# Turned rows for the feed-forward: blocks turned on VectorE and carried through DRAM, in place of transposes on TensorE

## The diff under test

VectorE turns 32x32 blocks of `x_nat` of layer 1's graphs 0, 1, 2 and 4 to 7 (`turn_blocks`). Four DMAs for each graph write the blocks to a DRAM tensor `x_again` at their turned places, in pieces of 128 bytes; one DMA (or three, for the second group) reads them back turned. Graph 3 is still turned by TensorE, with 3 transposes. ScalarE and VectorE split from SBUF instead of PSUM. The load of w13 moves from step 10 to step 14, as its staging area now holds the first group's turned x.

```diff
--- before.py
+++ after.py
@@ -76,6 +76,9 @@
 HELD_AFTER = {TURN_STEP: [0], TURN_STEP + 1: [2], TURN_STEP + 2: [4]}
 HELD = 5
 
+TURNED = [n for n in range(N, STEPS) if n % G < G - 1 or n // G == PHASES - 1]
+BLOCK_NO = {n: i for i, n in enumerate(TURNED)}
+
 EXPS_FIRST = [4 if n < 2 else 8 for n in range(STEPS)]
 
 GATE = [[5, 0, 6, 1, 7, 2, 8, 3, 9, 4, 10, 11], list(range(FC))]
@@ -91,6 +94,11 @@
 def out_parts(n):
 
     return [slice(0, D)] if n < N - 1 else [slice(0, D // 2), slice(D // 2, D)]
+
+
+def stores_of(n):
+
+    return sum(m <= n and m % G == n % G for m in TURNED)
 
 
 def at_least(eng, sem, value):
@@ -117,6 +125,8 @@
 def build(nc, x, x_turned, adj_in, q0, k0, v0, bv0, o0, bo0, q1, bq1, k1, bk1, v1, bv1, o1, bo1,
           w1, b1, w2, b2, alpha1, gamma1, alpha2, gamma2, out):
     x1 = nc.dram_tensor("x1", x.shape, F32, kind="Internal").ap()
+
+    x_again = nc.dram_tensor("x_again", [STEPS, D, P], F32, kind="Internal").ap()
 
     layers = [Layer(12, D), Layer(8, D // 8)]
     layer0, layer1 = layers
@@ -208,6 +218,29 @@
         w2_extra = sb("w2_extra", [P, 2, 2, D], F32R)
 
 
+        early_x = stage[:, 2, :, :]
+        late_x = [scores[:, 0:4, :].rearrange("p h k -> p (h k)"), scores[:, 4:8, :].rearrange("p h k -> p (h k)"),
+                  probs[:, 0, 0:4, :].rearrange("p h k -> p (h k)")]
+
+        def blocks_at(n):
+
+            if n < N:
+                return squares[:, :]
+            if n < N + G:
+                heads = (pT, scores)[n % 2][:, 8:11, :]
+            else:
+                heads = (pT[:, 0:3, :], pT[:, 3:6, :], probs[:, 1, 0:3, :], probs[:, 1, 3:6, :])[n % G]
+            return heads.rearrange("p h k -> p (h k)")
+
+        def early_cols(a):
+            return xT[:, a, :, 0:(G - 1) * P]
+
+        def last_cols(a):
+            return xT[:, a, :, (G - 1) * P:TOK]
+
+        def last_turned(b):
+            return b[:, 0:D].rearrange("p (c k) -> p c k", c=DC)
+
         held = [adj[:, 0:G, :].rearrange("p g k -> p (g k)")] + [
             buf.rearrange("p h k -> p (h k)") for buf in
             (pT[:, 8:12, :], scores[:, 8:12, :], probs[:, 0, 8:12, :], probs[:, 1, 8:12, :])]
@@ -224,7 +257,7 @@
         j_bank = bank[:, SB:SB + JB, :]
         o_bank = bank[:, 7, :]
 
-        turn_bank = [[j_bank[:, c, :] for c in range(DC)], [o_bank, s_bank[:, 3, :], j_bank[:, 0, :]]]
+        turn_bank = j_bank[:, 0, :]
 
         f_banks = [j_bank[:, i, :] for i in range(JB)] + [s_bank[:, 3, :]]
         F_AT = [k % JB if k < 2 * JB else (k + 1) % 4 for k in range(GROUPS * FC)]
@@ -269,6 +302,10 @@
         fin_ready = sem("fin_ready")
         x1_stored = sem("x1_stored")
 
+        blocks_made = sem("blocks_made")
+        blocks_stored = [sem(f"blocks_stored{g}") for g in range(G)]
+        early_loaded = [sem(f"early_loaded{ph}") for ph in range(PHASES)]
+        early_high = sem("early_high")
         turned = sem("turned")
         xT_free = sem("xT_free")
         hT_high = sem("hT_high")
@@ -350,7 +387,7 @@
                  "w13": (j_ready, last_use("Q", 3)), "w20": (j_ready, last_use("V", 3)), "w21": (op_ready, STEPS),
                  "w22": (op_ready, STEPS), "w24": (f_ready, FC), "w25": (f_ready, FC + PIECE)}
         LOAD_AT = {1: ["K1"], 2: ["Q1"], 3: ["V1"], 4: ["O1"], 6: ["w10"], 7: ["w11"], 9: ["w12"],
-                   10: ["w13"], 11: ["w20"], 12: ["w23"], 14: ["w21"], 15: ["w22"]}
+                   11: ["w20"], 12: ["w23"], 14: ["w21", "w13"], 15: ["w22"]}
         SPLIT_AT = {2: ["K1"], 3: ["Q1"], 4: ["V1"], 5: ["O1"], 7: ["w10"], 9: ["w11"], 10: ["w12"],
                     13: ["w20"], 14: ["w23"], 15: ["w13"]}
         PROJ_W = [{"K": 0, "Q": 1, "V": 2, "O": 3}, {"K": 4, "Q": 0, "V": 1}]
@@ -401,6 +438,35 @@
             def store_x1(n):
                 sp.wait_ge(fin_ready, n + 1)
                 sp.dma_start(x1[n], x_nat[:, n, :]).then_inc(x1_stored, 16)
+
+            def store_blocks(n):
+
+                sp.wait_ge(blocks_made, BLOCK_NO[n] + 1)
+                places = x_again[n].rearrange("(e b) (i a) -> i b e a", b=32, a=32)
+                for i in range(P // 32):
+                    sp.dma_start(places[i], blocks_at(n)[32 * i:32 * (i + 1), :].rearrange("b (e a) -> b e a", a=32)).then_inc(blocks_stored[n % G], 16)
+
+            def load_turned(n):
+
+                ph, cols = n // G, slice((n % G) * P, (n % G + 1) * P)
+                sp.wait_ge(blocks_stored[n % G], 64 * stores_of(n))
+                src = x_again[n].rearrange("(c p) k -> p c k", p=P)
+                if n < N + G:
+                    sp.dma_start(early_x[:, :, cols], src).then_inc(early_loaded[ph], 16)
+                else:
+                    for c in range(DC):
+                        sp.dma_start(late_x[c][:, cols], src[:, c, :]).then_inc(early_loaded[ph], 16)
+
+            def move_x(n):
+
+                store_blocks(n)
+                if n == TURNED[0]:
+                    sp.wait_ge(w_low, W_NO["V0"])
+                elif n == G:
+                    wait_emptied(sp, ("X", GROUPS, 0))
+                elif n == N:
+                    wait_emptied(sp, ("X", GROUPS + 1, 0))
+                load_turned(n)
 
             for c in range(DC):
                 sp.dma_start(tokens[0][:, c, :], tokens_v[0, :, c, :]).then_inc(tokens_loaded[c], 16)
@@ -432,7 +498,11 @@
 
                     wait_emptied(sp, *all_of("V", PHASES - 1))
                     load_vector("b2_b", b2, 2)
+                if n - 2 in TURNED and n - 2 < N + G:
+                    move_x(n - 2)
                 for name in LOAD_AT.get(n, []):
+                    if name == "w13":
+                        sp.wait_ge(hT_low, 1)
                     load_w(name)
                 if 2 <= n < N + 2:
                     store_x1(n - 2)
@@ -444,6 +514,10 @@
                 sp.dma_start(x1_back[g], x1[g]).then_inc(x1_loaded[g], 16)
             load_w("w24")
             load_w("w25")
+            for n in range(N + G, STEPS):
+                store_blocks(n)
+            for n in range(N + G, STEPS):
+                load_turned(n)
             for n in range(N):
                 if n >= 1 and n + G - 1 < N:
                     g = (n + G - 1) % G
@@ -577,14 +651,12 @@
                                    start=k == 0, stop=k == len(todo) - 1)
                 mm.then_inc(op_ready, 1)
 
-            def turn_h(t, c):
-                pe.wait_ge(fin_ready, N + G * (t + 1))
+            def turn_h():
+                pe.wait_ge(fin_ready, N + G)
 
                 wait_emptied(pe, *all_of("V", PHASES - 1))
-                if t == 1:
-                    pe.wait_ge(y_ready, STEPS)
-                for g in range(G):
-                    mm = pe.transpose(turn_bank[t][c][:, g * P:(g + 1) * P], x_nat[:, t * G + g, c * P:(c + 1) * P], ident[:, :])
+                for c in range(DC):
+                    mm = pe.transpose(turn_bank[:, c * P:(c + 1) * P], x_nat[:, G - 1, c * P:(c + 1) * P], ident[:, :])
                 mm.then_inc(turned, 1)
 
             def first(t, m):
@@ -606,7 +678,7 @@
                 for i, (c, a, b) in enumerate(todo):
                     if (a, b) == PARTS[0]:
 
-                        pe.wait_ge(hT_low, t * DC + c + 1)
+                        pe.wait_ge(hT_low, 1 if t == 0 else c + 2)
                     mm = pe.matmul(f_banks[F_AT[k]], w[:, a, c, (m % PIECE) * P:(m % PIECE + 1) * P], xT[:, b, c, :],
                                    start=i == 0, stop=i == len(todo) - 1)
                 mm.then_inc(f_ready, 1)
@@ -649,8 +721,7 @@
                 for use in MIDDLE[n]:
                     project(*use)
                 if n == TURN_STEP:
-                    for c in range(DC):
-                        turn_h(0, c)
+                    turn_h()
                 for m in HELD_EARLY.get(n, []):
                     first(0, m)
                 if n > 0:
@@ -670,8 +741,6 @@
             second(0, 0)
             second(0, 1)
             second(0, 2)
-            for c in range(DC):
-                turn_h(1, c)
             second(0, 3)
             for m in range(FC):
                 first(1, m)
@@ -743,16 +812,28 @@
                 act.activation(oT[:, HIGH, :, :].rearrange("p c k -> p (c k)"), o_bank[:, 0:D],
                                ACT.Copy).then_inc(o_high_done, 1)
 
-            def high_h(t, c):
-                act.wait_ge(turned, t * DC + c + 1)
-                if t == 1:
-
-                    act.wait_ge(xT_free, 1)
-                act.activation(xT[:, HIGH, c, :], turn_bank[t][c], ACT.Copy).then_inc(hT_high, 1)
+            def high_early(ph, last_use_of_xT):
+
+                act.wait_ge(early_loaded[ph], 16 * (G - 1))
+                act.wait_ge(j_ready, USE_NO[last_use_of_xT] + 1)
+                act.activation(early_cols(HIGH), early_x, ACT.Copy).then_inc(early_high, 1)
+
+            def high_first_h():
+                high_early(GROUPS, ("V", PHASES - 1, G - 1))
+                act.wait_ge(turned, 1)
```

(55 more changed lines are left out.)

## The program it belongs to

```python
# layer 0: graph attention, 12 heads of 32, then LayerNorm
x = layernorm(x + attention0(x, adj))
# layer 1: attention with 8 heads of 48, RMSNorm, feed-forward (384 -> 1536 -> 384), RMSNorm
h = rmsnorm(x + attention1(x, adj), alpha1, gamma1)
ff = silu(h @ w1 + b1) @ w2 + b2
y = rmsnorm(h + ff, alpha2, gamma2)
x = layernorm(x + y)
```

## The kernel as it stood

| what | value |
|---|---|
| time, median of 3 | 274.33 us |
| the profiled execution: time, span | 274.4 us, 272.5 us |
| busy share: TensorE, VectorE, ScalarE, GpSimd | 95%, 66%, 58%, 56% |
| chain that ended last: TensorE | 95% |
| all DMA packets | 17,102, 20.58 MB; 3,376 under 512 bytes |
| mean granted TensorE clock, cores 0 to 7 | 0.990 to 0.996 |

### Profiler output for the unedited kernel

How to read it: one execution, slowest core, us unless ns; L and a number is a source line. 1 busy time by engine, 2 the same in 40 slices (tenths; PEclk the granted TensorE clock), 3 DMA queues, 4 the chain that set the end, 5 groups by cost and what they waited for, 6 DMA issues and landing times.

```text
span 272.5 us, 6095 instructions; the slowest of 8 cores (270.9 to 272.5 us)
## 1 busy us (share of the span) xinstructions
PE 259.5 (95%) x2080; PEld 228.7 (84%) x2080; DVE 180.6 (66%) x608; ACT 158.7 (58%) x480; POOL 151.8 (56%) x182
## 2 busy tenths in 40 slices
PE   1999999999999999999999999999999999999990
PEld 1789887899888799888899888788999988899980
DVE  2448977999997967737685664588564664326664
ACT  3447977998899678484855985698100267530000
POOL 1005655687767785678779779549931436003331
PEclk9999999999999999999999999999999999999996
DMA  6989654004513320600013003505011012000011
GB/s 126 245 222 267 118 143 149 2 1 120 147 8 111 125 49 32 188 17 4 2 34 116 29 1 89 124 23 169 5 58 60 11 47 61 0 0 2 30 49 37
DMA packets 17102, 20.58 MB, mean 76 GB/s; under 512 B 3376, under 2 KB 16304, under 8 KB 17072
## 3 DMA queue, kind: packets, MB, share of 16 engines
q1 hardware_dynamic: 17072, 20.20, 26.9%
HBM read 17.05 MB, written 3.15 MB: 74 GB/s over the span
## 4 chain that ended last, share of the span: by engine, by line
PE 95%; DMA 1%; DVE 1%; issue 1%; POOL 0%; ACT 0%; POOLq 0%; SPq 0%; DVEq 0%
PE bank L630 18%; PE bank L610 18%; PE bank L480 14%; PE bank L477 10%; PE bank L576 9%; PE bank L546 6%; PE bank L507 6%; PE bank L522 4%; PE bank L560 4%; DMA stage<-in_L_gnn_Wk_dram 1%; PE bank L566 1%; PE bank L533 1%; PE bank L493 1%; PE bank L587 1%; POOL z_scalars L1198 0%
## 5 line engine op out<-in xcount | busy, mean ns | idle before, releaser
L724 ACT ACTIVATE probs<-scores,neg_max 128x128 f32<-128x128 f32 x160 | 62.2, 395 | 11.8 <-DVE neg_max L917 10.2
L610 PE MATMUL bank<-xT,w_slot 128*128 128x512 f32 x216 | 51.2, 393 | 0.0
L1152 POOL TENSOR_TENSOR probs<-probs,weight 128x512 f32<-128x512 f32 x40 | 40.6, 1041 | 17.5 <-DVE weight L938 15.0
L610 PEld LDWEIGHTS bank<-xT,w_slot 128*128 128x128 f32 x216 | 40.1, 188 | 8.6 <-issue 0.4
L917 DVE CUSTOM_DVE_ANT_0 scores<-bank,adj 128x128 f32<-128x128 f32 x160 | 35.0, 286 | 0.4 <-PE bank L522 0.3
L724 ACT ACTIVATION_READ_ACCUMULATOR probs<-scores,neg_max 128x1 f32 x160 | 30.8, 193 | 0.0
L736 ACT ACTIVATE pT<-bank 128x512 f32<-128x512 f32 x40 | 21.1, 590 | 11.7 <-PE bank L546 11.7
L480 PE MATMUL bank<-xT,w_slot 128*128 128x512 f32 x108 | 27.0, 397 | 0.0
L975 DVE TENSOR_TENSOR gT<-bank,gT 128x512 fp32r<-128x512 f32 x24 | 16.2, 689 | 16.1 <-ACT gT L775 15.9
L1198 POOL TENSOR_TENSOR z_scalars<-z_scalars,minus_half 128x1 f32<-128x1 f32 x8 | 6.4, 798 | 33.5 <-DVE z_scalars L990 33.5
L480 PEld LDWEIGHTS bank<-xT,w_slot 128*128 128x128 f32 x108 | 19.7, 188 | 4.0
(11 more groups left out here) (128 smaller groups left out, 520.2 us busy)
## 6 DMA issues: line engine op xcount, KB each, us to landing
stage<-in_L_gnn_w_dram SPq DMA_DIRECT2D x8, 576.0 KB, 4.5
x_nat<-in_x_dram SPq DMA_DIRECT2D x2, 768.0 KB, 15.2
x<-x_nat SPq DMA_DIRECT2D x8, 192.0 KB, 3.5
v<-x SPq DMA_DIRECT2D x8, 192.0 KB, 2.7
out_dram<-xb SPq DMA_DIRECT2D x7, 192.0 KB, 1.9
probs<-in_x_turned_dram SPq DMA_DIRECT2D x3, 256.0 KB, 6.6
pT<-in_x_turned_dram SPq DMA_DIRECT2D x1, 768.0 KB, 13.0
stage<-in_L_gnn_Wk_dram SPq DMA_DIRECT2D x3, 192.0 KB, 6.8
```

Of the source, the lines that this page charges most:

```text
L610: mm = pe.matmul(f_banks[F_AT[k]], w[:, a, c, (m % PIECE) * P:(m % PIECE + 1) * P], xT[:, b, c, :], start=i == 0, stop=i == len(todo) - 1)
L724: op = act.activation(probs[:, n % 2, h, :], scores[:, h, :], ACT.Exp, scale=-1.0, bias=neg_max[:, n % 2, h:h + 1], accum_out=row_sum[:, n ...
L1152: pool.tensor_tensor(probs[:, n % 2, hs, :], probs[:, n % 2, hs, :], weight[:, n % 2, hs].unsqueeze(2).to_broadcast([P, HB, P]), ALU.mult) ...
```

## On the chip

The kernel now needs 0.98% more time.

The changed kernel takes 277.53 us (median) beside 274.8 us for the kernel before on the same chips: a ratio of 1.0098, 95% interval 1.0074 to 1.0121, so slower by 2.7 us. In some executions one die is slowed as a whole; the ratio leaves those out, the two medians do not.

A forecast was written before the change was run, and what follows sets the result against it. TensorE was taken to bound the kernel (busy 95% of the span). 274.3 + 2.2 (late first turn) - 1.3 (second turn) = 275.2 us; contention and small VectorE stalls made it 275.4 us, range 272.3 to 279.0.

The forecast's parts named there:

- the saved transposes of the first turn: First turn: 9 of 12 TensorE transposes of x removed, a gain of 1.0 us, swallowed by the wait for x.
- the other side: Small pieces bring x back by 149 us, all 2.3 us stay, 272.2 us; chance 0.27 for faster by over 0.2%.
- The late return from DRAM: First turn: x back from DRAM at 152 to 153 us, first feed-forward product at 155.4, 2.2 us late.
- 2.9 us from x to product: First turn: ScalarE and VectorE split the returned x, about 2.9 us to the first product needing it.
- The second turn: All 12 transposes removed, 1.3 us kept; stores and loads end near 208 us, x wanted at 211.06, no TensorE wait.
- the first output store might hold VectorE: Second turn: the first output store queues behind the stores and loads of x and may hold VectorE; no size given.
- small stalls: VectorE: with contention, push the sum up a little, from 275.2 to 275.4 us.
- contention with other work: Contention, place not given: with small VectorE stalls, pushes the sum up a little, from 275.2 to 275.4 us.

## Looking back

### Why the prediction was right, and which term was mis-sized

The prediction was 275.4 us, slower, with the reason that the saved transposes of the first turn are lost in a wait for x from DRAM and those of the second are kept. The direction and the place are right; the size is short. The ratio of 1.0098 is 2.7 us; the forecast had 1.1. The forecast's figure for the other side, 272.2 us if all 2.3 us were kept, does not add up: 274.3 less 2.3 is 272.0, and either lies just below the stated range, which begins at 272.3.

The main cause of the outcome is the wait of TensorE ahead of the first product of the feed-forward, in step 13, where it needs the first group's x split into a high and a low part, and the lower clock behind that wait on some cores. The profile shows it on every core (1.7 to 3.3 us, none before). Putting only the first turn through DRAM gave a ratio of 1.0117, putting only the second 0.9978. The loss has three parts. They overlap, so their sizes do not add up, but the runs tell them apart:

- **The late return from DRAM.** With graph 2, the last of the three of the first turn that went through DRAM, turned by TensorE again, nothing waits for a DMA there and no core's clock fell; the ratio went from 1.0098 to 0.9998, the part of the clock included. The forecast put x of graph 2 back at 152 to 153 us, 2.6 to 3.6 us after TensorE's first transpose of the first turn, and the first product 2.9 us later. On the slowest core of the profiled execution, core 2, it was 3.1 us after the transpose and 3.2 us more. But that is one core: on four of the eight x was back 1.2 to 1.4 us after the transpose. The stores took 4.4 to 5.7 us from the first issue to the load's issue, the load 2.5 to 3.6. The product started 2.57 us late on core 2 (6.30 us after the first transpose, 3.73 before), where the forecast had 2.2, and 1.0 us late on those four. The step was sized about right for the core that sets the time, and treated as if there were one time for eight.
- **The coarse release, which the forecast did not name as a cause.** VectorE, which writes the low parts, comes to this split after the scores of step 14, before and after the change. Before, each third released the product; the change has one signal after the whole, so the product starts about 1.0 us late even where x has long been back. The whole also takes longer, 2.7 us instead of 1.9 with two graphs turned by TensorE, as VectorE's subtraction from SBUF runs beside an addition of GpSimd. From these durations we estimate 0.8 of the 1.0 us for the slower subtraction (1.78 less 0.94 us); no run takes it away by itself, and the finer release hides it. In thirds, with nothing else changed but the PSUM bank of three transposes, the ratio fell from 1.0098 to 1.0013, and with graph 2 on TensorE from 0.9998 to 0.9947, the wait from 1.4 to 0.3 us on all cores. The forecast's 2.9 us from x to product took this for a part of the DMA's chain. On the four cores where x came late it was that (3.2 us). On the other four VectorE began its large subtraction 2.4 to 2.6 us after the first transpose and ended it at 4.1 on each, so it was not the moment of x's return that set their start.
- **The clock, the missing term of the sum.** This is the term that was mis-sized: the forecast held the products behind the wait at their old durations, so it stood at nothing. On core 2 the granted clock went to 0.50, the level of 1.2 GHz, after the wait, and the stretch from the first held product to the second took 6.84 us instead of 4.28; on core 5 5.83 us. On the others it stayed at 4.2 to 4.3. Filling the wait with 2.3 us of products whose results are thrown away kept the clock up on all eight cores of the profile and took 1.2 us off (1.0098 to 1.0053). This is what makes the time 277.5 and not about 276.3.

For core 2 the terms are 2.57 us of late start, 2.56 of clock, 0.50 ahead of the products with a piece of w2 (w24) whose low part came later, and -1.34 for the second turn; the forecast had 2.2, 0, 0 and -1.3.

The second turn was right in its main number: 1.34 us gained for 1.3 forecast, the last load issued 9 us before x was wanted, and no wait of TensorE for it. The forecast's worry that the first output store might hold VectorE cost nothing that TensorE shows. VectorE's added work did cost something by another way, 0.3 us of wait of TensorE, on every core, for the low part of a piece of w2 (w24), put down in the forecast only as small stalls. With only this turn through DRAM the kernel gained 0.6 us.

That the stores' number of packets was the trouble as such, by contention with other work, is not borne out: with six of seven blocks still going through DRAM and the finer release the kernel was 0.5% faster than before.

What the runs don't settle is why x comes back up to 2.0 us later on some cores than on others (7.3 to 9.3 us from the first store's issue), and why the clock fell after a wait of 2.0 us on core 5 but not after 2.4 us on core 1, nor, with only the first turn through DRAM, after 3.2 us on core 7. Other transfers share x's way: a weight load of 576 KB is issued 2.8 us ahead of the first store, and loads of 384 and 192 KB about 0.4 and 1.0 us behind the load of x. No run moves them, so what they cost x is open.

### What to carry to other kernels

A detour that takes work off the bottleneck engine is worth its saving only if the last piece is back before that engine comes to it; take for the detour the inputs that are ready a step earlier, and leave the last one on the old way. Count what releases the consumer as well: merging three signals into one cost about as much here as the detour had won (1.4 us; without it the kernel with two graphs turned by TensorE was 1.5 us faster than the kernel before). And where one engine sets the time and its clock is gated, a wait of 2 or 3 us can cost nearly twice its length (3.3 us of wait and 2.6 of slow products on core 2), on whichever of the cores it hits, and the slowest core is the time.

### What the runs showed of the hardware

VectorE's split from SBUF was dearer than the one from PSUM while GpSimd worked beside it. With two graphs turned by TensorE, the subtraction of 128x768 from a PSUM bank took 0.94 us and the same shape from SBUF 1.78 us; GpSimd's addition ran from 151.49 to 152.50 us, and VectorE's, begun at 151.53, ended 0.81 us after that. The page "SBUF — State Buffer" of the Trainium skill (Who interferes with whom) says that a VectorE instruction with two inputs in SBUF contends with a GpSimd instruction that reads SBUF; these rows agree. In the changed kernel the 128x1152 subtraction took 1.36 us on core 2, with GpSimd idle beside it, and 1.73 on core 4. With the split in thirds and the same two graphs turned by TensorE, the first piece from SBUF, begun beside GpSimd's addition, took 1.25 us, and the next one, behind it, 0.41, as long as from PSUM (core 3):

```profile
150.09 1.00 POOL L1254 TENSOR_TENSOR xb<-x_nat,bo_b 128x384 f32<-128x384 f32 x1
...
150.12 1.25 DVE L1065 TENSOR_TENSOR xT<-stage,xT 128x256 fp32r<-128x256 f32 x1
...
151.29 0.41 DVE L1066 TENSOR_TENSOR xT<-bank,xT 128x256 fp32r<-128x256 f32 x1
...
151.63 0.41 DVE L1065 TENSOR_TENSOR xT<-stage,xT 128x256 fp32r<-128x256 f32 x1
```

VectorE's transpose of 32x32 blocks costs little: 0.57 us for 128x384 elements. TensorE's twelve transposes of four such tiles had cost 1.34 us, so VectorE needs 2.3 us, for the blocks alone, where TensorE had the whole in 1.3; but it was not the bottleneck.

The four stores of one graph, 1,536 pieces of 128 bytes, were through in 4.4 to 5.7 us from the first issue in the first turn, on the eight cores. To issue the four took 1.9 to 3.9 us of that, and one store of 48 KB landed in 1.8 to 3.1 us (medians by source, core 2). The load of the 192 KB behind them took 2.5 to 3.6 us until ScalarE could start.
